# Two graph-attention layers: layer 1's broadcast rows issued directly ahead of the gathering

**Trace summary.** The page is one execution under the profiler, slowest core; times in us unless marked ns, Lnnn a source line. Parts: engine busy times, 40 slices in busy tenths (PEclk is TensorE's granted clock), DMA queues, the critical chain, the costliest instruction groups (busy, mean ns, idle before and its releaser), DMA issues.

```text
span 1839.6 us, 34873 instructions
## 1 busy us (share of the span) xinstructions
PE 1407.6 (77%) x11824; PEld 1120.1 (61%) x11872; DVE 1226.3 (67%) x3016; ACT 914.0 (50%) x2183; POOL 724.4 (39%) x813
## 2 busy tenths in 40 slices
PE   5696878779696796878779687886969779596644
PEld 4484746657485674746657475764847557374544
DVE  3356757668675675757668675776767677676747
ACT  3555363645536365463645636355563636536231
POOL 4033434435243353524335343343524335343434
PEclk9897989979798997989989898898989889898866
DMA  4000100001000010100001000010100001000000
GB/s 138 1 24 1 39 4 12 30 1 40 0 29 11 0 40 0 40 0 20 20 0 40 0 29 11 0 40 0 40 0 20 20 0 40 0 20 1 1 18 18
DMA packets 37644, 34.27 MB, mean 19 GB/s; under 512 B 18400, under 2 KB 37600, under 8 KB 37600
## 3 DMA queue, kind: packets, MB, share of 16 engines
q1 hardware_dynamic: 37600, 33.71, 5.9%
HBM read 21.12 MB, written 12.58 MB: 18 GB/s over the span
## 4 chain that ended last, share of the span: by engine, by line
issue 49%; POOL 22%; PE 12%; DVE 9%; ACT 5%; POOLq 1%; DMA 1%; SPq 0%; ACTq 0%; DVEq 0%
DVE Mp L583 3%; POOL part L939 3%; POOL X L1003 2%; POOL G L1011 2%; POOL hy L994 2%; POOL h L968 2%; PE bank L338 2%; POOL xb L974 2%; PE bank L339 2%; ACT probs L871 2%; PE bank L340 2%; POOL h L945 2%; POOL G L1021 2%; POOL G L1020 1%; PE bank L442 1%
## 5 line engine op out<-in xcount | busy, mean ns | idle before, releaser
L583 DVE SCALAR_TENSOR_TENSOR Mp<-bank,d_neg,adj_n 128x256 bf16<-128x256 f32 x768 | 317.3, 476 | 38.8 <-PE bank L358 38.6
L442 PE MATMUL bank<-probsT,v_sb 128*64 128x256 f32 x768 | 140.0, 499 | 188.0 <-ACT probsT L892 188.0
L871 ACT ACTIVATE probs<-bank,nmax 128x256 f32<-128x256 f32 x384 | 176.7, 473 | 120.9 <-DVE nmax L704 120.6
L1003 POOL TENSOR_TENSOR X<-G,X 128x792 bf16<-128x792 f32 x64 | 109.3, 1708 | 303.2 <-ACT X L901 303.2
L704 DVE TENSOR_REDUCE nmax<-bank 128x2 f32<-128x512 f32 x192 | 123.4, 685 | 123.0 <-PE bank L411 122.9
L442 PEld LDWEIGHTS bank<-probsT,v_sb 128*64 128x64 f32 x768 | 57.9, 169 | 237.2 <-ACT probsT L892 204.0
L389 PEld LDWEIGHTS bank<-X,Mp 128*128 128x128 bf16 x4608 | 181.0, 105 | 30.5 <-issue 16.0
L389 PE MATMUL bank<-X,Mp 128*128 128x66 bf16 x4608 | 194.8, 204 | 4.4 <-DVE Mp L583 4.4
L358 PE MATMUL bank<-sT,sel 128*128 128x256 bf16 x384 | 79.6, 291 | 144.8 <-DVE Mp L583 125.3
L939 POOL TENSOR_TENSOR part<-part 128x198 f32<-128x198 f32 x128 | 75.8, 613 | 214.1 <-DVE part L604 214.1
L907 ACT ACTIVATE X<-G 128x792 bf16<-128x792 f32 x64 | 55.2, 863 | 173.2 <-POOL G L1011 173.2
(11 more groups left out here) (142 smaller groups left out, 4047.0 us busy)
## 6 DMA issues: line engine op xcount, KB each, us to landing
x_sb<-in_x SPq DMA_DIRECT2D x16, 768.0 KB, 4.7
out<-hy SPq DMA_DIRECT2D x32, 384.0 KB, 2.4
adj_u<-in_adj SPq DMA_DIRECT2D x16, 128.0 KB, 4.5
adjT_u<-in_adjT SPq DMA_DIRECT2D x16, 128.0 KB, 2.5
y<-in_Wq SPq DMA_DIRECT2D x1, 576.0 KB, 5.9
hr<-in_Wk SPq DMA_DIRECT2D x1, 576.0 KB, 9.4
hy<-in_Wv SPq DMA_DIRECT2D x1, 576.0 KB, 9.4
gl<-in_Wf SPq DMA_DIRECT2D x1, 576.0 KB, 10.3
```

Of the source, the lines that this page charges most:

```text
L442: last = nc.tensor.matmul(ctx[side * HD:(side + 1) * HD, g * NODES:(g + 1) * NODES], v_sb[:, 2 * g + k, head * HD:(head + 1) * HD], probsT ...
L583: last = nc.vector.scalar_tensor_tensor(Mp[:, n % 2, k, j, :], o[:, k * NODES:(k + 1) * NODES], d_neg[:, t, head + k:head + k + 1], adj_n[ ...
L871: nc.scalar.activation(probs[:, n % 4, q, :], o[:, q * NODES:(q + 1) * NODES], ACT.Exp, bias=nmax[:, n % 4, q:q + 1], accum_out=rsum[:, n ...
L1003: nc.gpsimd.tensor_tensor(X[:, t, 2, :, :, :].rearrange(f3), G[:, t % 2, :, :, :].rearrange(f3), X[:, t, 1, :, :, :].rearrange(f3), ALU.su ...
```

**Starting point.**

- time, median of 3 runs: 1846.22 us (1845.89 to 1853.79)
- the profiled execution's own time: 1841.43 us
- its span: 1839.6 us
- TensorE matmul / weight load busy: 77% / 61%
- VectorE / ScalarE / GpSimd busy: 67% / 50% / 39%
- mask tiles on VectorE, L583: 317.3 us busy, 768 instructions, 476 ns each
- idle of TensorE before row matmuls, L358: 144.8 us, of it 125.3 us ended by the masks
- idle of TensorE before context matmuls, L442: 188.0 us, ended by ScalarE's probsT

**Reference program.**

```python
h = relu(layernorm(x))
x = x + L0(h, adj)          # softmax(q k^T / 8 + mask) v, then Wf
h = relu(layernorm(x))
x = x + L1(h, adj)
# L1:
h    = einsum('bnd,ade->bane', feat_in, W)         # 12 heads of 32
attn = attn_src + swapaxes(attn_dst, 2, 3)         # from tanh(h)
attn = where(attn >= 0, attn, 0.2 * attn)
attn = softmax(where(~adj, -999.0, attn), axis=-1)
feat = elu(einsum('banm,bame->bane', attn, h) + b)
gate = sigmoid(feat_in @ H_w.T + H_b)
out  = gate * feat + (1 - gate) * feat_in
```

**Change tried.** The calls of `s_rows` move within TensorE's queue; what is computed, the banks and the semaphores stay the same. In the head, unit 7's rows go behind the transposes of p0. In the slots, a unit's rows go behind the projection. In the odd steps, the rows go behind the context matmuls. At the end, unit 6's rows go behind the first two thirds of the output product. In each place they now stand directly before the gathering of the unit before.

```diff
-        if p2 is not None:
-            s_rows(EARLY + 1, p2)
         if p0 is not None:
             for c in range(KC):
...
                     last = nc.tensor.transpose(o[:, seg(t)], hn[:, t, seg(c)], ident[:, :])
                 last.then_inc(use0.sem, 1)
         if p2 is not None:
+            s_rows(EARLY + 1, p2)
             gather(EARLY, p2)
         for slot in range(SLOTS):
             n = EARLY + 1 + slot
-            if p2 is not None and n + 1 < UNITS:
-                s_rows(n + 1, p2)
             if p0 is not None:
                 what, k = PROJECTIONS[slot]
...
                 last.then_inc(use0.sem, 1)
+            if p2 is not None and n + 1 < UNITS:
+                s_rows(n + 1, p2)
             if p2 is not None and n < UNITS:
                 gather(n, p2)
...
+            if p0 is not None and s % 2 == 1 and 0 <= s - 3 < UNITS:
+                context((s - 3) // 2)
             if p1 is not None and 0 <= s - FIRST < EARLY:
                 s_rows(s - FIRST, p1)
-            if p0 is not None and s % 2 == 1 and 0 <= s - 3 < UNITS:
-                context((s - 3) // 2)
             if p1 is not None and 0 <= s - FIRST - 1 < EARLY - 1:
                 gather(s - FIRST - 1, p1)
...
-        if p1 is not None:
-            s_rows(EARLY, p1)
         if p0 is not None:
...
                 output(t, range(KC - 1))
         if p1 is not None:
+            s_rows(EARLY, p1)
             gather(EARLY - 1, p1)
```

**Outcome.** Faster: a run takes 3.3% less time than it did.

The changed kernel took 1787.93 us (median of 4 runs, 1785.23 to 1789.71), the kernel before 1847.49 us beside it: a ratio of 0.967, 95% interval 0.9643 to 0.9698, or 60 us less. The profiled execution took 1786.40 us with a span of 1784.5 us, against 1841.43 us and 1839.6 us before.

A forecast was written before the change was run, and what follows sets the result against it. The in-order TensorE queue, standing still for VectorE's masks, was taken as the bound. 3.0 + 1.16 - 0.3 = 3.9 us a pair in about 14 of 16 pairs gave 54 us, taken as 50: 1796 us, range 1778 to 1826.

The forecast's parts named there:

- The boundary of two bodies would give 3.0 us a body: Pair boundary: transposes run while VectorE makes masks, so the first projection starts near 852.9 instead of 855.99, 3.0 us.
- From there each slot only rotates the same work: Slots after the first projection: same work in rotated order, masks still fitting behind a projection; no gain or loss counted.
- The output product gets rid of 1.16 us: At the output product: a third wait for masks, 1.16 us a pair, goes away.
- Rows behind the context matmuls cost 0.3 us in an odd step: Attention step at 927: rows that filled the 2.38 us before the context matmuls now stand behind them, losing about 0.3 us.
- The sum: Whole pair: 3.0 + 1.16 - 0.3 = 3.9 us, in about 14 of 16 pairs 54 us.
- The 4 us that were then taken off for VectorE's queue: VectorE's own queue may give a little of the gain back, so 50 us was taken instead of 54.
- The slower end: Rows behind context matmuls reach VectorE 2 us late in 15 pairs, boundary gain swallowed: 1876 us; over 0.5% slower, chance 0.06.

**Why the prediction was right.**

The main cause: TensorE stood still in its own queue at row matmuls that waited for VectorE's masks, with work behind them that needed no mask. With the rows moved behind that work, the way from the output product to the next body's first projection, which crosses the boundary of two bodies, went from 14.85 to 11.70 us (medians of 13 bodies), the way from the gathering ahead of the output product to that product from 2.24 to 0.75 us, and a whole body from 109.68 to 105.80 us (means of 13). With the rows ahead of the output product moved alone the kernel took 1809.68 us instead of 1843.99, with those in the body's head alone 1821.68, with those in the slots alone 1836.87; with all three and the odd steps as before, 1782.28. So the three places make the whole gain and the odd steps none that shows.

The rival is TensorE's clock, and the traces speak against it. Three bodies before the change ran from the output product to the next first projection at a granted clock of 1.00 throughout and took 14.76 to 14.84 us; all 13 after it, also at 1.00, took 11.62 to 11.70. Over the span TensorE's busy time fell by 21 us (1407.6 to 1386.4) and its idle time by 34; but with the slots alone the busy time fell by 25 us and the span by only 4, so less busy time by itself is not worth its length.

The sum of the waits is no measure of the gain either. TensorE's waits for masks ahead of row matmuls fell from 125.3 to 53.8 us over the span; with the odd steps as before they were 77.1 us, and the kernel was as fast. With one place changed alone they were 131.2 us (head), 131.6 (slots) and 120.8 (output product): what one move wins comes back in part at the next rows.

The work behind a waiting matmul could not pass it: before the change the twelve transposes, which need no mask, ran only after the 2.07 us that the rows ahead of them waited. The Trainium skill, "PSUM — Partial Sum Buffer", section "Engine vs sequencer instructions", says that matmuls start and complete in program order; the trace agrees, in that after the move the same transposes run without that wait.

Point by point:

- *The boundary of two bodies would give 3.0 us a body.* It did: from the output product to the next first projection a body took 15.16 us before (10.01 + 5.15) and 11.67 after (7.46 + 4.21), 3.5 us less; by the medians, which leave out the few longer bodies, 3.15 us less. VectorE's three hT_lo follow its last y tile without a gap, as was said, and the first projection no longer waits. That both moves are needed showed when they were made singly: with the head alone 1.66 us of wait stayed ahead of the first projection.
- *From there each slot only rotates the same work.* This step was wrong by 1.0 us a body. The stretch of the projections grew by 0.48 us, since rows between a projection and its gathering cost TensorE 0.23 us where they took 0.14, and one more pair of rows stands in it. The next 0.53 us went through VectorE. The masks still fit behind a projection, but the partial sums that VectorE takes up behind them started 7.44 us after the first projection instead of 6.23. GpSimd, which adds them up, came later with them and had no gap left, VectorE waited for it, and the first scores waited 2.13 us for VectorE instead of 1.60. With the slots changed alone all these numbers are the same, with the head or the output product alone they are those of before.
- *The output product gets rid of 1.16 us.* This was right, and about right in size: the rows' move took 1.47 us from the start of the gathering to the output product (2.22 to 0.75 us), of which 0.23 comes back where the rows now stand. Alone this move gave 1.54 us a body in the trace and 34 us in the timed runs, the largest of the three; of the 34, 19 are this wait (1.24 in each of 15 bodies), and what makes the rest is open.
- *Rows behind the context matmuls cost 0.3 us in an odd step.* No run shows this cost: with the odd steps as before the kernel had a ratio of 0.9665 (0.9624 to 0.9707), with them moved 0.967 (0.9643 to 0.9698).
- *The sum.* 3.0 + 1.16 - 0.3 = 3.9 us a body stands against 3.88 measured. That it meets the number so closely is luck: the boundary gave 3.5, the steps and the start of the output product 1.7 where 0.9 was forecast, and 1.3 went in between (0.48, 0.53 and 0.29) where nothing was forecast. The 4 us that were then taken off for VectorE's queue have a counterpart in the 0.53 us a body, about 7 us in 14 bodies; but as the sum was met without them, they took the forecast further from the measured 1787.93 us, to 1796. The 54 us of the sum over 14 bodies are what the profiled executions show (1841.43 against 1786.40 us, 55 us less); the timed runs have 60.
- *The slower end* (rows reaching VectorE late in the odd steps, the boundary's gain swallowed) did not come: in the odd step of the trace VectorE stood 1.84 us for the rows of its masks, but its queue waits there for scores anyway (2.20 us before the change, 0.65 after).

TensorE's clock was left out of the sum and shifts single parts of it. Most of the 0.29 us by which the way from the first scores to the transpose of sT grew comes from 3 of 13 bodies at a mean granted clock of 0.94 instead of 1.00. From the output product to the next transposes a body took 11.0 to 11.2 us in 3 of 13 bodies before the change and 9.6 to 9.7 in the others; after it all 13 took 7.4 to 7.5. With only the slots moved 10 of 13 took 11.2 us, and with only the head moved 6 of 13 took 8.7 to 8.8 instead of 7.2. In each of these 19 bodies TensorE had stood 2.27 or 2.28 us right ahead of the product; in one of them, with the slots moved, its first matmuls then ran at a granted clock of 0.55. The Trainium skill, "TensorE: Matmul & The Clock Gate", section "What's actually happening", says that the clock has two levels, 1.2 and 2.4 GHz, set by how busy TensorE has been; the trace agrees on the two levels, since matmuls of that product started 0.32 us apart in the stretch at 0.55 and 0.17 to 0.18 us apart behind it.

**What to carry to other kernels.**

In an engine that works its queue in order, an instruction that waits holds up all behind it: put it directly ahead of its own consumer or behind work that doesn't need it, and look where several waits on the same producer follow one another, for moving one alone leaves the next. A rotation of a loop is not free: count the slack of every engine's queue, also of the one that isn't the bottleneck. Here GpSimd had a gap of 0.25 us before its sums, and masks that came later used it up. For what a wait of TensorE is worth, take the start of the instruction ahead of it and of the one behind from a place without a wait, and not only the idle time; and take off what the moved instructions cost where they now stand.

**What the runs showed of the hardware.**

- The same 237 matmuls of one kernel took 37.05 us in one body and 40.14 in another of the same execution, at mean granted clocks of 0.86 and 0.70. TensorE's longest wait for ScalarE in this stretch was 8.66 us in the first and 8.80 in the second.
- Moves that leave the instructions the same shifted where the clock falls: with the slots alone 10 of 13 bodies took 11.2 us from the output product to the next transposes, against 3 of 13 before, and with all three moves no body had such a longer one.
- Executions of one kernel differ by up to 0.9% (1801.88 to 1817.68 us with the output product's rows moved alone), as much as a small change is worth.
